# Attention in a list-scheduled order, with the pieces of the row maxima formed on GpSimd

## The edit

The order of attention is worked out ahead by a small list scheduler, `plan_attention`, which keeps a clock for each engine and at each step gives TensorE the item that can start first: a stack transpose, a ring item, a pair of transposed scores, or a set of outputs. ScalarE and GpSimd get orders from the same model. The last tile's stack transposes become part of it (through bank 6 instead of banks 4 and 5), so that the projection loop has one step fewer; some of group 0's early units move one step. The maxima's transposes stand at other places of the ring. `finish_half` moves from VectorE to GpSimd, but for the joining of the two parts of the second half.

```diff
-LAG = 2
-def spread(g):
-    ...                     # deals ring items out behind each pair, by columns
+def stream_items():
+    items = [("u", 0, u) for q in range(LAST_Q - 1, TT) for u in range(NU) if UNITS[u][1] == q]
+    for g in range(KVH):
+        follow = [("u", g + 1, u) for u in range(NU)] if g + 1 < KVH else []
+        if follow:
+            follow.insert(NU0 + 10, ("t0", g + 1))
+        follow.insert(min(4, len(follow)) if g else 0, ("t1", g))
+        items += follow
+    return items
+STACK_BANK = [4 + j % 2 for j in range(3 * (TT - 1))] + [6] * 3
+def plan_attention():
+    LAT, DRAIN, ROWS = 0.06, 0.17, 2.1
...
+                w, heads = UNITS[item[2]][3:]
+                now["dve"] = red[item] = max(now["dve"], scored[item] + LAT) + 0.065 + len(heads) * w / 960
...
+                if what[0] == "exp":
+                    expq.pop(0)
+                    now["act"] = ex[what[1:]] = at + 0.172 + 2 * (HALF - PUNITS[what[2]][2]) / 1200
...
+                if what[0] == "mask":
+                    maskq.pop(0)
+                    now["pool"] = mask[what[1:]] = at + 0.64
+                elif what[0] == "fin":
+                    finq.pop(0)
+                    now["pool"] = at + 0.9
+                    most["t1" if what[2] else "t0", what[1]] = now["pool"]
...
+    while stq or pvq or ring or stackq:
+        follow()
+        choices = []
...
+        if ring:
+            item = ring[0]
+            at = max(now["pe"], bank_free(item))
+            if item[0] == "u":
+                at = max(at, can_score(item))
+                choices.append((at, 2, "one"))
+            else:
+                choices.append((max(at, most.get(item, FAR) + LAT), 1, "max"))
+        if stq:
+            g, i, p = stq[0]
+            at = now["pe"]
+            if g or i:
+                at = max(at, ex.get(before(stq[0]) + (p,), FAR) + LAT)
+            if p == 0 and i in (0, HALF1):
+                at = max(at, rows.get(("t1" if i else "t0", g), FAR) + LAT)
+            choices.append((at, 3, "st"))
+        if pvq:
+            g, i = pvq[0]
+            at = max(now["pe"], ex.get((g, i, 1), FAR) + LAT)
+            if DIAG[i]:
+                at = max(at, mask.get((g, i), FAR) + LAT)
...
+            choices.append((at, 4, "pv"))
+        at, _, what = min(choices)
...
+            key = stq.pop(0)
+            now["pe"] = at + (HALF - PUNITS[key[1]][2]) / 2400 + 0.006
...
+            key = pvq.pop(0)
+            now["pe"] = at + 0.18 + (HALF - PUNITS[key[1]][2]) / 600 + 0.01
...
+PE_ORDER, ACT_ORDER, POOL_ORDER = plan_attention()
...
 TensorE:
-                for s in range(TT + 2):
+                for s in range(TT + 1):
...
+                for what in PE_ORDER:
+                    if what[0] == "stack":
+                        stack_transpose(TT - 1, what[1])
+                    elif what[0] == "st":
+                        scores_transposed(*what[1:])
+                    elif what[0] == "pv":
+                        outputs(*what[1:])
+                    else:
+                        ring(what[1])
 VectorE:
-                    if item[2] == NU0 - 1:
-                        finish_half(item[1], 0)
                     if item[2] == NU - 1:
-                        finish_half(item[1], 1)
+                        dve.drain()
+                        dve.tensor_tensor(rmax[:, 16:32], rmax[:, 16:32], rmax[:, 32:48], ALU.max).then_inc(parts_joined, 1)
...
-                    dve.tensor_scalar(mb[half][:, 0:16], m, -1.0 / ONE, None, ALU.mult)
-                    dve.drain()
-                    dve.scalar_tensor_tensor(mb[half][:, 16:32], m, -1.0 / ONE, mb[half][:, 0:16],
-                                             ALU.mult, ALU.subtract).then_inc(max_ready, 1)
 GpSimd:
+                    pool.tensor_scalar(nm[:], m, -1.0 / ONE, None, ALU.mult)
+                    pool.drain()
+                    pool.tensor_copy(mb[half][:, 0:16], nm[:])
+                    pool.drain()
+                    pool.tensor_tensor(mb[half][:, 16:32], nm[:], mb[half][:, 0:16], ALU.subtract).then_inc(max_ready, 1)
```

More of the change, by code:

```diff
@@ L70, in early_plan @@
     plan = []
-    for step in range(3, TT + 2):
+    for step in range(3, TT + 1):
         if step == TT:
             plan.append((step, ("t0", 0)))
-        plan += [(step, ("u", 0, u)) for u in range(NU) if UNITS[u][1] == step - 3]
-    return plan
[L78 to L88, removed]
@@ L91, in item_cost @@
[L91 to L98, removed]
-def spread(g):
[L103 to L117, removed]
+        units = [("u", 0, u) for u in range(NU) if UNITS[u][1] == step - 3]
@@ new lines, in early_plan @@
+        if step == TT:
+            units = EARLIER[4:] + units
+        if step == TT - 1:
+            EARLIER.extend(units)
+            units = units[:4]
+        plan += [(step, item) for item in units]
+    return plan
+def stream_items():
[7 more added lines that the diff above has]
+    return items
@@ L120 @@
+STACK_BANK = [4 + j % 2 for j in range(3 * (TT - 1))] + [6] * 3
+EARLIER = []
 EARLY = early_plan()
-STREAM = [spread(g) for g in range(KVH)]
-SEQ = [item for _, item in EARLY] + [item for g in range(KVH) for part in STREAM[g] for item in part]
+STREAM = stream_items()
 BANK_OF, BEFORE, RANK = {}, {}, {}
[L124 to L128, removed]
+_last, _turn = {}, 0
+for _step, _item in EARLY + [(TT + 1, item) for item in STREAM]:
+    _bank = 7
+    if _step >= TT:
@@ L134, with before, act_choices, pool_choices @@
     if _item[0] == "u":
-        RANK[_item] = _units
-        _units += 1
-PER_BATCH = _units
+        RANK[_item] = len(RANK)
+PER_BATCH = len(RANK)
+def plan_attention():
+    LAT, DRAIN, ROWS = 0.06, 0.17, 2.1
+    FAR = 1e9
+    pe, act, pool = [], [], []
+    now = {"pe": 0.0, "act": 0.5, "dve": 3.0, "pool": 2.0}
+    stq = [(g, i, p) for g in range(KVH) for i in range(NP) for p in range(2)]
+    pvq = [(g, i) for g in range(KVH) for i in range(NP)]
+    ring = list(STREAM)
+    expq, rawq = list(stq), [(g, half) for g in range(KVH) for half in range(2)]
+    redq = [item for item in ring if item[0] == "u"]
+    maskq = [(g, i) for g, i in pvq if DIAG[i]]
+    vq = list(range(2, KVH))
+    finq = [(0, 1)] + [(g, half) for g in range(1, KVH) for half in range(2)]
+    stackq = [0, 1, 2]
+    st, ex, pv, scored, red, mask = {}, {}, {}, {}, {}, {}
+    most, moved, freed, copied, turned = {("t0", 0): 0.0}, {}, {}, {}, {}
+    rows = {("t0", 0): 0.0}
+    stacked = {}
+    held = {bank: None for bank in BANKS}
+    vcopy = {0: 0.0, 1: 0.0}
+    def before(key):
+        g, i = key[0], key[1]
+        return (g, i - 1) if i else (g - 1, NP - 1)
+    def act_choices():
+        out = []
+        for j, at in turned.items():
+            if j not in stacked:
+                out.append((max(now["act"], at + LAT), 0, ("stack", j)))
+        if expq and expq[0] in st:
+            g, i, p = expq[0]
+            at = st[expq[0]] + LAT
+            n = NP * g + i - SLOTS
+            if n >= 0 and p == 0:
+                at = max(at, pv.get((n // NP, n % NP), FAR) + LAT)
+            out.append((max(now["act"], at), 3, ("exp",) + expq[0]))
+        if rawq:
+            last = (rawq[0][0], HALF1 - 1 if rawq[0][1] == 0 else NP - 1)
+            if last in pv:
+                out.append((max(now["act"], pv[last] + LAT), 2, ("raw",) + rawq[0]))
+        for item, at in moved.items():
+            if item not in freed:
+                out.append((max(now["act"], at + LAT), 1, ("max", item)))
+        return [c for c in out if c[0] < FAR]
+    def pool_choices():
+        out = []
+        if maskq and maskq[0] + (1,) in ex:
+            out.append((max(now["pool"], ex[maskq[0] + (1,)] + LAT), 0, ("mask",) + maskq[0]))
+        if finq:
+            g, half = finq[0]
+            unit = ("u", g, NU0 - 1 if half == 0 else NU - 1)
+            if unit in red:
+                out.append((max(now["pool"], red[unit] + LAT), 1, ("fin",) + finq[0]))
+        if vq and (vq[0] - 2, NP - 1) in pv:
+            out.append((max(now["pool"], pv[vq[0] - 2, NP - 1] + LAT), 2, ("v", vq[0])))
+        return out
+    def follow():
+        while True:
+            if redq and redq[0] in scored:
+                item = redq.pop(0)
+                w, heads = UNITS[item[2]][3:]
+                now["dve"] = red[item] = max(now["dve"], scored[item] + LAT) + 0.065 + len(heads) * w / 960
+                if item[2] == NU - 1:
+                    now["dve"] = red[item] = now["dve"] + 0.3
+                continue
+            choices = act_choices()
+            if choices:
+                at, _, what = min(choices)
+                act.append(what)
+                if what[0] == "exp":
+                    expq.pop(0)
+                    now["act"] = ex[what[1:]] = at + 0.172 + 2 * (HALF - PUNITS[what[2]][2]) / 1200
+                elif what[0] == "raw":
+                    rawq.pop(0)
+                    now["act"] = copied[what[1:]] = at + 0.6
```

(155 more changed lines are left out.)

53 lines of the change are left out of this document (24 added, 29 removed).

## What the kernel has to compute

```python
# x: (4, 1024, 512); 32 heads, 8 key/value heads, head size 16, causal
def _L0_attn_ref(x, Wq, Wk, Wv, Wo):
    q = (x @ Wq).reshape(B, S, N_HEADS, HEAD_DIM).transpose(0, 2, 1, 3)
    k = (x @ Wk).reshape(B, S, N_KV_HEADS, HEAD_DIM).transpose(0, 2, 1, 3)
    v = (x @ Wv).reshape(B, S, N_KV_HEADS, HEAD_DIM).transpose(0, 2, 1, 3)
    q = _apply_rope(q, cos, sin)
    k = _apply_rope(k, cos, sin)
    k = jnp.repeat(k, 4, axis=1)
    v = jnp.repeat(v, 4, axis=1)
    scores = jnp.einsum('bhqd,bhkd->bhqk', q, k) / jnp.sqrt(jnp.float32(HEAD_DIM))
    scores = jnp.where(causal[None, None], scores, neg)
    probs = jax.nn.softmax(scores.astype(jnp.float32), axis=-1).astype(x.dtype)
    out = jnp.einsum('bhqk,bhkd->bhqd', probs, v)
    return out.transpose(0, 2, 1, 3).reshape(B, S, D_MODEL) @ Wo

x = x + _layernorm(_L0_attn_ref(_layernorm(x), Wq, Wk, Wv, Wo))
x = x + _layernorm(_L0_ffn_ref(_layernorm(x), ...))   # 64 experts, top 6, and a shared expert
```

## Where the time went without the edit

| what | before |
|---|---|
| time, median of 3 runs | 2540.56 us (2537.55 to 2584.29) |
| profiled execution, span | 2542.5 us |
| TensorE matmuls busy | 2112.5 us (83%) |
| VectorE busy | 1340.8 us (53%) |
| ScalarE busy | 1067.3 us (42%) |
| GpSimd busy | 677.2 us (27%) |

### One profiled run, no edit

How to read it: one execution, slowest core, us unless ns; L and a number is a source line. 1 busy time by engine, 2 the same in 40 slices (tenths; PEclk the granted TensorE clock), 3 DMA queues, 4 the chain that set the end, 5 groups by cost and what they waited for, 6 DMA issues and landing times.

```text
span 2542.5 us, 41278 instructions
## 1 busy us (share of the span) xinstructions
PE 2112.5 (83%) x12707; PEld 1004.0 (39%) x12707; DVE 1340.8 (53%) x2959; ACT 1067.3 (42%) x1568; POOL 677.2 (27%) x793
## 2 busy tenths in 40 slices
PE   6899888988999789888997898889978969978840
PEld 3433325544333255443332555333325534444420
DVE  4666644646676356466663564676635512211138
ACT  3455562334555624445555234455552312211100
POOL 2111113631111136311111362111113612222238
PEclk9777789997777889978778999787789989989975
DMA  3112222410000022100000111000001189998988
GB/s 115 43 51 85 85 84 89 150 60 5 10 6 10 10 84 84 41 5 10 10 6 22 56 61 34 5 10 10 9 15 56 61 260 330 332 278 263 277 251 289
DMA packets 108130, 232.81 MB, mean 92 GB/s; under 512 B 24423, under 2 KB 24423, under 8 KB 107920
## 3 DMA queue, kind: packets, MB, share of 16 engines
q1 hardware_dynamic: 81072, 191.07, 22.1%
q0 software_dynamic: 24576, 35.07, 5.7%
q10 hardware_dynamic: 2272, 4.06, 0.4%
HBM read 141.59 MB, written 126.48 MB: 105 GB/s over the span
## 4 chain that ended last, share of the span: by engine, by line
PE 63%; DVE 11%; issue 9%; DMA 7%; ACT 4%; POOL 3%; DVEq 2%; POOLq 1%; SPq 0%; ACTq 0%
PE ps L609 13%; PE ps L539 9%; DVE rmax L1061 6%; DMA gx<-dispatch_scratch 5%; PE ps L496 5%; PE ps L630 5%; PE ps L748 5%; PE ps L695 4%; PE ps L721 3%; PE ps L780 3%; PE ps L734 2%; PE ps L497 2%; PE ps L514 2%; PE ps L546 2%; PE ps L722 2%
## 5 line engine op out<-in xcount | busy, mean ns | idle before, releaser
L1061 DVE TENSOR_REDUCE rmax<-ps 128x1 f32<-128x512 f32 (+3 forms) x1280 | 739.4, 631 | 371.5 <-PE ps L549 220.5
L888 ACT ACTIVATE pr<-ps 128x1024 f32<-128x1024 f32 (+3 forms) x768 | 601.7, 810 | 387.0 <-PE ps L630 383.1
L539 PE MATMUL ps<-kT,qT 48*128 48x512 f16 (+3 forms) x1536 | 467.7, 395 | 59.4 <-DVE rmax L1061 47.5
L609 PE MATMUL ps<-pr,v_ones 128*32 128x512 f32 (+3 forms) x3072 | 412.9, 615 | 45.6 <-ACT raw L878 42.6
L1338 POOL TENSOR_SCALAR_AFFINE_SELECT pr<-pr 128x512 f32<-128x512 f32 x256 | 162.7, 636 | 885.1 <-ACT pr L888 885.1
L630 PE MATMUL ps<-qT,kT 50*128 50x512 f16 (+3 forms) x1536 | 373.4, 383 | 15.9 <-ACT pr L888 9.9
L539 PEld LDWEIGHTS ps<-kT,qT 48*128 48x128 f16 x1536 | 130.2, 102 | 477.1 <-DVE rmax L1061 239.5
L1382 POOL DMA_INDIRECT dispatch_scratch<-x,slot_i x192 | 189.8, 989 | 68.4 <-issue 57.0
L546 PE MATMUL ps<-above,sel 64*128 64x128 bf16 x1024 | 205.3, 248 | 0.0
L748 PE MATMUL ps<-gu_sb,gxT 128*128 128x384 f32 x512 | 201.8, 520 | 0.0
L1401 POOL DMA_INDIRECT acc_scratch<-eo,etok x64 | 98.6, 1541 | 315.6 <-DVE eo L1215 265.2
(11 more groups left out here) (148 smaller groups left out, 2564.5 us busy)
## 6 DMA issues: line engine op xcount, KB each, us to landing
gu_sb<-w_gu_dram SPq DMA_DIRECT2D x64, 768.0 KB, 6.5
dn_sb<-w_dn_dram SPq DMA_DIRECT2D x64, 384.0 KB, 8.9
dispatch_scratch<-blank SPq DMA_DIRECT2D x8, 2308.0 KB, 8.1
gx<-dispatch_scratch SPq DMA_DIRECT2D x64, 288.5 KB, 5.3
xin<-x_dram SPq DMA_DIRECT2D x32, 256.0 KB, 2.7
acc_scratch<-blank SPq DMA_DIRECT2D x32, 256.0 KB, 2.1
xres<-x_dram SPq DMA_DIRECT2D x32, 256.0 KB, 3.3
x_scratch<-x SPq DMA_DIRECT2D x32, 256.0 KB, 2.0
```

Source lines behind the costliest of these rows:

```text
L539: last = pe.matmul(o, qT[r:r + SROWS, half, 2 * g + h // 2, q % QPH * P:(q % QPH + 1) * P], kT[r:r + SROWS, g, kh * HALF:kh * HALF + w], s ...
L609: last = pe.matmul(ps[32 * h:32 * h + 32, 6, c0:HALF], v_ones[g % 2][:, kt, :], pr[i % SLOTS][:, h, 0:HALF - c0], start=kt == 0, stop=kt = ...
L888: act.activation(pr[i % SLOTS][:, 2 * pair:2 * pair + 2, 0:HALF - c0], ps[:, 2 + 2 * pair:4 + 2 * pair, 0:HALF - c0], ACT.Exp, scale=facto ...
L1061: dve.tensor_reduce(dst[:, heads[0] % 2, heads[0] // 2:heads[0] // 2 + n, q % QPH], ps[:, BANK_OF[item], 0:n * w].rearrange("p (h k) -> p ...
```

## A guess before measuring

TensorE was taken as the bound, its granted clock making the group 34.2 us long; 90 us over 28 groups plus 20 at four batch starts, 2540.6 less 110, gave 2430 us, between 2350 and 2515.

## Timing with the edit

New time over old: 0.9048, so faster.

| what | before | after |
|---|---|---|
| median, us | 2558.93 (2537.55 to 2584.29, 4 runs) | 2302.66 (2287.06 to 2343.28, 4 runs) |
| ratio, with its 95% interval | | 0.9048 (0.8963 to 0.9134) |
| profiled execution, span, us | 2542.5 | 2301.7 |
| mean granted clock of TensorE | 0.853 | 0.921 |

A forecast was written before the change was run, and what follows sets the result against it.

The forecast's parts named there:

- The main cause, the clock: Steady attention groups: TensorE's clock at 0.50 for some 13.4 us costs 6.5 us a group, which the new order could remove.
- The reason given for the fall: Near a group's end, score matmuls wait for VectorE's row-max reductions, TensorE busy 1.05 of 1.50 us; soon after, the clock falls.
- in part of the groups only, a mean saving of 3.2 us: Attention groups: the thinned stretch disappears in some only, saving 3.2 us on average, 90 us over 28 groups.
- The closing group: Last group of each attention batch: expected to stay as it is.
- waits that come back: Steady groups: 1 to 2 us of waits return since VectorE's 23.8 us mostly fill the group, which takes about 29.
- the pieces on GpSimd: Attention: VectorE's small maxima pieces move to GpSimd, idle 26.1 us a group; no saving of their own was given.
- the start of a batch: Dropping the extra step, with TensorE waits of 2.69 and 1.79 us, saves 5 us at each of four starts, 20 together.
- The rival of a slower kernel: Attention order planned at full clock: low stretches grow 4 us a group, kernel about 2600 us; slower by over 2% 0.07.
- The rival in between: Attention groups: only idle time shrinks, 1 to 1.5 us each, clock pattern kept, kernel 2500 us; within 2% 0.17.
- The expert loop: The loop outside attention: expected to stay as it is.

## Afterwards

### Why the prediction was right in its direction and wrong in its size

The forecast was 2430 us, 2350 to 2515; the kernel took 2302.66 us, 0.9048 of before (0.8963 to 0.9134).

**The main cause, the clock: right.** The kernel became faster because TensorE's granted clock no longer falls to half in each steady group of attention. The prediction said that each group loses 6.5 us to a stretch of 13.4 us at half clock, and that an order which fills the short waits ahead of the fall could remove it. After the change steady groups ran at a granted clock of 1.00 (0.80 before), and the same matmuls took 24.97 us instead of 30.90. Half of the 13.7 us measured for a low stretch is 6.85, and 30.90 less 6.85 is 24.05, an estimate close to the 24.97. The strongest evidence is the old order with two discarded float32 matmuls of 128 rows added per group in that stretch: with 2.25 us of extra work in each group, it took 2427.94 us, 0.9502 of before (0.9422 to 0.9583), and its steady groups 30.1 us instead of 34.1. Four such matmuls in the same stretch left a low stretch of 3.4 us or none in most groups, but cost 5.1 us a group and waits besides: groups of 33.9 us, 1.0174 of before (1.008 to 1.0269). The same four some 20 us later in the group left the low stretches at 10.2 to 13.7 us, made groups of 37.9 us on average, and the kernel took 1.0702 of before (1.063 to 1.0775).

**The reason given for the fall: not confirmed.** The prediction tied the fall to the short waits ahead of it, where TensorE was busy for 1.05 of 1.50 us. With the waits filled by score matmuls issued twice, TensorE was busy for 1.45 to 1.50 of 1.50 us and the clock still fell, mostly for 10.2 us in a group instead of 13.7. That the new order removed the fall is measured; that it did so by filling short waits is not shown, for it also brought the output matmuls closer together (the longest gap between them fell from 4.5 to 2.9 us).

**The step that failed: "in part of the groups only, a mean saving of 3.2 us".** The low stretch went from every steady group, not from some. Six groups of the second batch sum to 163.0 us against 204.5, a saving of 6.9 us each, and over all four batches the saving is 173.5 us or 7.2 us a group, over twice the size forecast. The prediction spread it over seven groups a batch, 28 x 3.2 = 90 us; it came in six, 24 x 7.2 = 173, as the first group of a batch, which starts at the low clock, gained nothing between its two output copies (28.2 us against 26.4). The closing group stayed, as forecast (20.8 against 20.5 us).

**The second failed term: waits that come back.** The prediction added 1 to 2 us of waits to the group once the clock was full, to reach 29 us, since VectorE would fill most of it. VectorE does fill it (22.94 of 25.8 us), but TensorE's idle time fell, from 3.3 to 0.8 us. Before, VectorE starved in the cold half of a group, behind sets of output matmuls at half clock (waits of 1.7 to 2.6 us), and TensorE waited for VectorE in the warm half. With the clock even and the order interleaved, neither engine is idle for long; VectorE's idle time ahead of its reductions fell from 371.5 to 188.0 us over the kernel (to 201.5 with the new order alone, to 347.3 with the move to GpSimd alone). So a steady group lost 8.4 us: 5.9 of TensorE's busy time and 2.5 of its idle time.

**A term that had no price: the pieces on GpSimd.** The prediction named the move and gave it nothing. With the old order and the move alone, steady groups took 30.7 us instead of 34.1, and their low stretch 3.4 us instead of 13.7, though the closing group grew from 20.5 to 22.9 us, the batch period fell by 8.8 us only and the kernel's ratio, 0.9882 (0.9659 to 1.0106), doesn't separate it from no change. With the new order and the pieces back on VectorE the kernel took 0.9335 (0.9159 to 0.9511) of before, not 0.9048: the clock fell again in parts of the groups, which took 26.4 to 31.5 us in one batch. Over 24 groups the mean is 34.2 us before, 32.0 with the move alone, 29.4 with the order alone and 26.9 with both. The three small instructions take 0.25, 0.20 and 0.22 us on GpSimd:

```profile
706.65 0.25 POOL L1466 TENSOR_SCALAR nm<-rmax 128x16 f32<-128x16 f32 x1 [2.95 <-DVE rmax L1217]
707.03 0.20 POOL L1468 CAST mb<-nm 128x16 f16<-128x16 f32 x1
707.38 0.22 POOL L1470 TENSOR_TENSOR mb<-nm,mb 128x16 f16<-128x16 f32 x1
```

Before, the pair on VectorE stood between the reductions for which TensorE was waiting, in the very stretch that ended in the fall of the clock:

```profile
801.68 0.69 DVE L1061 TENSOR_REDUCE rmax<-ps 128x1 f32<-128x512 f32 x1 [0.50 <-PE ps L549]
802.55 0.17 DVE L1078 TENSOR_SCALAR mb<-rmax 128x16 f16<-128x16 f32 x1 [0.17 <-issue]
802.80 0.17 DVE L1080 SCALAR_TENSOR_TENSOR mb<-rmax,mb 128x16 f16<-128x16 f32 x1
802.91 4.87 DVE L1061 TENSOR_REDUCE rmax<-ps 128x1 f32<-128x512 f32 x8
```

From the end of the reduction at 802.37 to the start of the next at 802.91 it is 0.54 us. The two parts together are what keeps the clock at full in every steady group. That the move works by these half microseconds fits, as TensorE's waits for reductions ahead of score matmuls fell, over the kernel, from 52.0 to 23.8 us when the pieces left VectorE in the new order, but no run isolated them; in the old order the move took those waits from 47.5 to 44.2 us only.

**The third failed term: the start of a batch, over twice the size.** 5 us a batch were forecast, from two waits of 2.69 and 1.79 us. From the last projection matmul to the first exponentials it took 19.8 to 20.3 us before and 10.4 after, and to the second output copy of the first group 65.6 to 66.1 before and 53.9 to 54.3 after: about 11.7 us a batch, 47 over four instead of 20. The step that was dropped cost more than its two longest waits. Some 10 us of this were lost between the last output copy of a batch and the next batch's first projection matmul (430.4 us before, 440.4 after, over three batches), where the code is the same; why is open. The low clock at the start, 30.7 us long in the first batch, stayed.

**The rival of a slower kernel fell.** It held that an order planned with durations at full clock would stall once the clock is at half. Between the two output copies of a batch's first group, which begins at the low clock, the new order does lose a little (28.2 us against 26.4), but the clock recovers and the order then fits. The rival in between, that idle time alone shrinks by 1 to 1.5 us a group while the clock keeps its pattern, fell as well: the idle time shrank by 2.5 us and the low stretch went.

**Why the clock falls is settled in part.** The stretch ahead of the fall in the old order had 4.5 us without an output matmul, only matmuls of 48 and 50 rows and one small transpose, with waits of 0.21 to 0.35 us between ahead of the fall. Doubling those score matmuls left TensorE busy for 1.45 to 1.50 of 1.50 us and the clock fell all the same; two or four float32 matmuls of 128 rows held it. Whether it is the rows, the float32 operands or both that matter was not tried. The Trainium skill, on its page "TensorE: Matmul & The Clock Gate", section "The HAM clock gate", says that the clock has two states, half and full, set by how busy the array has lately been. The two levels agree with the traces (0.50 and 1.00); the busy time of the profile, however, isn't the measure of it here, as the doubled score matmuls show. The same page, in "A second HAM failure mode: psum-queue depth-cycling", tells of a kernel whose clock swings because TensorE pauses briefly between matmuls while it cycles through PSUM banks. The old order shows that picture, with its ring of three banks and its short waits, but the pauses aren't the whole of it here: with the doubled score matmuls they were nearly gone and the clock fell.

**The expert loop added to the profiled difference, and is not shown to do so by the change.** It took 357.9 us after and 391.4 before in the profiled executions, 361.8 to 406.5 us in five kernels with the old order of attention, and 386.4 us with the new order and the pieces on VectorE. So of the 240.8 us between the two profiles about 211 lie ahead of the last output copy: 173 in the 24 groups, and 38 in the starts of batches and what stands between batches. The other 30 were no term of the forecast, which held the expert loop constant; whether anything of them comes with the change is open.

### What to carry to other kernels

Where the granted clock falls once per period of a loop, price the low stretch as half its length (here 6.85 us, against 5.9 us that TensorE's busy time then fell by) and look at which matmuls run ahead of the fall, not only at how long TensorE waits there. Here another order and a small move gave all of that back, in every steady period. A cheap test before any rescheduling is to add two discarded float32 matmuls of 128 rows at that place: if the period shortens with work added, the clock is the bound. If it doesn't, that proves nothing, since four of them cost all that the clock gave. Small dependent instructions on the engine that paces TensorE are worth moving to an idle one, and are to be counted with the waits that they cause and not with their own fraction of a microsecond.

### What the hardware showed that was not expected

- Two discarded float32 matmuls per group (128 x 128 weights, 512 columns, 2.25 us together) made a group of 34.1 us one of 30.1. Four in the same stretch (5.1 us together) made it 33.9, at a granted clock of 0.95 to 1.00 in the two groups shown.
- The clock fell with TensorE busy for 1.45 to 1.50 of 1.50 us with matmuls of 48 and 50 rows, and stayed at 1.00 with it busy for 0.86 to 1.29 of 1.50 us around a few matmuls of 128 rows.
